# Layer norm on GpSimd, the evacuation of its transposes and one state cast on VectorE, in a gated-slot-attention layer

**Profiler page.** The page is one execution under the profiler, slowest core; times in us unless marked ns, Lnnn a source line. Parts: engine busy times, 40 slices in busy tenths (PEclk is TensorE's granted clock), DMA queues, the critical chain, the costliest instruction groups (busy, mean ns, idle before and its releaser), DMA issues.

```text
span 1932.5 us, 22975 instructions; the slowest of 8 cores (1925.9 to 1932.5 us)
## 1 busy us (share of the span) xinstructions
PE 1298.6 (67%) x8172; PEld 782.2 (40%) x8172; DVE 788.0 (41%) x1793; ACT 547.7 (28%) x1169; POOL 43.4 (2%) x80
## 2 busy tenths in 40 slices
PE   2406595866759586675958667595866759586674
PEld 1203262534426253442625344262534426253442
DVE  2234434354343435434343543434354343435433
ACT  1002332323233232323323232332323233232322
POOL 0000000000000000000000000000000000000000
PEclk9757596867859586785958678595867859586786
DMA  6770000000000000000000000000000000000000
GB/s 180 240 238 23 11 12 33 12 23 22 23 12 12 33 12 22 23 23 11 12 33 12 23 23 22 11 12 33 12 23 22 22 12 12 33 12 22 23 1 22
DMA packets 19135, 65.76 MB, mean 34 GB/s; under 512 B 2256, under 2 KB 3664, under 8 KB 19024
## 3 DMA queue, kind: packets, MB, share of 16 engines
q0 software_dynamic: 12736, 47.19, 7.0%
q1 hardware_dynamic: 6288, 17.12, 2.8%
HBM read 47.52 MB, written 16.78 MB: 33 GB/s over the span
## 4 chain that ended last, share of the span: by engine, by line
PE 52%; DVE 23%; ACT 10%; issue 7%; DMA 6%; DVEq 1%; ACTq 0%; SPq 0%; POOL 0%; POOLq 0%
PE pB L167 17%; PE pA L167 15%; PE pC L167 8%; PE pF L167 5%; DVE hv L828 3%; PE pD L167 3%; PE pE L167 2%; PE pT L172 2%; DVE lnscr L296 2%; ACT xn_bf L886 2%; DVE xn_bf L335 1%; DVE tmp L780 1%; DVE fstage L583 1%; DVE tmp L578 1%; DVE hv_bf L833 1%
## 5 line engine op out<-in xcount | busy, mean ns | idle before, releaser
L167 PE MATMUL pC<-wo_sb,xn_bf 128*128 128x512 bf16 x256 | 113.1, 622 | 57.9 <-ACT xn_bf L886 57.9
L167 PE MATMUL pA<-wrt_sb,fstage 128*128 128x512 bf16 x256 | 62.2, 387 | 70.3 <-DVE xtail L468 70.3
L788 ACT CAST hk_bf<-hk_sb 128x512 bf16<-128x512 f32 x32 | 19.7, 617 | 292.4 <-DVE hk_sb L784 285.2
L905 DVE TENSOR_TENSOR ob<-pC,fstage 128x512 f32<-128x512 f32 x32 | 22.1, 692 | 184.7 <-PE pC L167 184.7
L172 PE MATMUL pT<-identb_sb,xn_bf 128*128 128x128 bf16 x256 | 32.5, 306 | 91.9 <-DVE xnT L359 66.9
L172 PE MATMUL pT<-identb_sb,k_sb 128*128 128x128 bf16 x256 | 34.4, 280 | 76.0 <-ACT kT_sb L675 76.0
L492 DVE TENSOR_TENSOR Am_sb<-pD,mask_sb 128x512 bf16<-128x512 f32 x16 | 11.1, 692 | 179.7 <-PE pD L167 179.6
L167 PE MATMUL pD<-v_sb,spp 128*64 128x256 bf16 x64 | 19.6, 410 | 96.0 <-ACT o_bf L800 96.0
L167 PEld LDWEIGHTS pC<-wo_sb,xn_bf 128*128 128x128 bf16 x256 | 32.9, 138 | 118.9 <-issue 118.9
L507 DVE CAST l_hi<-t_l 128x512 bf16<-128x512 f32 x16 | 6.8, 427 | 181.8 <-ACT t_l L503 181.8
L167 PE MATMUL pF<-wo_sb,xn_bf 128*128 128x512 bf16 x256 | 78.1, 460 | 0.0
(11 more groups left out here) (163 smaller groups left out, 2677.5 us busy)
## 6 DMA issues: line engine op xcount, KB each, us to landing
out<-ob POOLq DMA_DIRECT2D x32, 512.0 KB, 2.9
xb<-x POOLq DMA_DIRECT2D x30, 512.0 KB, 4.3
stage<-wq POOLq DMA_DIRECT2D x2, 1024.0 KB, 8.5
fstage<-wq SPq DMA_DIRECT2D x2, 1024.0 KB, 8.2
fstage<-wk SPq DMA_DIRECT2D x2, 1024.0 KB, 6.9
stage<-wk POOLq DMA_DIRECT2D x2, 1024.0 KB, 6.3
fstage<-wv SPq DMA_DIRECT2D x2, 1024.0 KB, 6.5
stage<-wv POOLq DMA_DIRECT2D x2, 1024.0 KB, 6.9
```

The source lines that it names most:

```text
L167: e.matmul(out=o, lhsT=l, rhs=r, start=st, stop=sp),
L788: em("scalar", lambda e: e.copy(out=hk_bf[:], in_=hk_sb[:]), waits=[("V", val("V")), ("S", val("S"))], inc="S")
L905: em("vector", lambda e, b=bank, h2=h2, j=j, par=par: e.tensor_tensor(out=out_sb[par][:, h2 * 512:(h2 + 1) * 512], in0=b[:, 0:512], in1=fs ...
```

**Timings so far.**

| what | value |
|---|---|
| median of 2 runs | 1934.47 us (1933.68 to 1935.26) |
| profiled execution, its own time | 1933.98 us |
| profiled execution, span of the slowest core (core 4) | 1932.5 us |
| spans of the eight cores | 1925.9 to 1932.5 us |
| TensorE busy | 1298.6 us (67%) |
| VectorE busy | 788.0 us (41%) |
| ScalarE busy | 547.7 us (28%) |
| GpSimd busy, all of it DMA issues and four memsets | 43.4 us (2%) |
| chain that ended last: TensorE / VectorE / ScalarE / issue | 52% / 23% / 10% / 7% |
| mean granted TensorE clock, per core | 0.752 to 0.755 |

**Task.**

```python
xn = _layernorm(x, axis=-1)
x = x + attn(xn, Wq, Wk, Wv, Wf, g_norm_w, Wo) + ffn(xn, W_r, W_k, W_v, mu_r, mu_k)

# attn
q = silu(x @ Wq); k = silu(x @ Wk); v = x @ Wv
f = log_sigmoid(x @ Wf) / 8; s = 1 - exp(f)
# one step of the recurrence, 4 heads
hk = hk * exp(f_t) + k_t (x) s_t
p  = softmax(q_t * scale @ hk)
hv = hv * exp(f_t) + s_t (x) v_t
o_t = p @ hv
out = (rmsnorm(o) * g_norm_w) @ Wo
# ffn: x_prev is x one token earlier
r = sigmoid(mix(x, x_prev, mu_r) @ W_r.T)
k = mix(x, x_prev, mu_k) @ W_k.T
out = r * (square(relu(k)) @ W_v.T)
```

**Change tried.** Three edits. The normalisation itself (add the negative mean, multiply by the reciprocal deviation, two operations of 128x1024 a superchunk) goes from VectorE to GpSimd, with a semaphore G of its own. The four evacuations of its transposes go to VectorE, where two were on ScalarE. The cast of hk to bf16 goes from ScalarE to VectorE, right behind the update of hk.

```diff
-        sem_names = ("XIN", "XIN2", "WIN", "WIN2", "WC", "OUT0", "OUT1", "T", "V", "S")
+        sem_names = ("XIN", "XIN2", "WIN", "WIN2", "WC", "OUT0", "OUT1", "T", "V", "S", "G")
...
             for j in (0, 1):
                 c = 2 * sc + j
+                xi = xin_val[c]
                 co = 4 * j
-                em("vector", lambda e, c=c, j=j, co=co: e.tensor_scalar(
+                em("gpsimd", lambda e, c=c, j=j, co=co: e.tensor_scalar(
                     out=xn_bf[:, j * 1024:(j + 1) * 1024], in0=xb[c % 2][:],
                     scalar1=lnscr[:, co + 1:co + 2], scalar2=lnscr[:, co + 2:co + 3],
                     op0=ALU.add, op1=ALU.mult),
-                   waits=([("S", rstd_done), ("T", xnbf_free[0]), ("V", val("V"))]
-                          if j == 0 else ()), inc="V")
-            xn_done = val("V")
-            p0_state["xn_done"] = xn_done
+                   waits=([xi, ("S", rstd_done), ("V", var_done), ("T", xnbf_free[0])]
+                          if j == 0 else [xi]), inc="G")
+            p0_state["xn_done"] = ("G", val("G"))
...
-                    if r == 0:
+                    if evac_eng == "vector":
                         em("vector", lambda e, d=dst, b=bank: e.tensor_copy(
...
+            em("vector", lambda e: e.tensor_copy(out=hk_bf[:], in_=hk_sb[:]),
+               waits=[("V", val("V"))], inc="V")
+            hkbf_done[0] = val("V")
             reader(pF, "V")
-            em("scalar", lambda e: e.copy(out=hk_bf[:], in_=hk_sb[:]),
-               waits=[("V", val("V")), ("S", val("S"))], inc="S")
-            hkbf_done[0] = ("S", val("S"))
```

More of the change, by code:

```diff
@@ L286, in build_program @@
         hvbf_done = [0]
-        hkbf_done = [("S", 0)]
+        hkbf_done = [0]
         out_n = [0]
@@ L351, in emit_P0_trans @@
                         i = r * 4 + ii
-                        w = ([("V", xn_done), CONSTS] + bank_gates(bank)) if ii == 0 else ()
+                        w = ([xn_done, CONSTS] + bank_gates(bank)) if ii == 0 else ()
                         tr(bank[:, ii * 128:(ii + 1) * 128],
@@ L452, in emit_P @@
             em("vector", lambda e: e.tensor_copy(out=xnprevT[:, 1:2048], in_=xnT[:, 0:2047]),
-               waits=[("V", allw), CONSTS, ("S", xnT_doneS)])
+               waits=[("V", allw), CONSTS])
             em("vector", lambda e: e.tensor_copy(
@@ L616, in emit_R_ha @@
                     for ii in range(2):
-                        wi = ([hkbf_done[0]] if (h == 0 and ii == 0) else ())
+                        wi = ([("V", hkbf_done[0])] if (h == 0 and ii == 0) else ())
                         mm(pC[:, j * 256 + h * 64: j * 256 + h * 64 + 64],
```

**Effect.** New time over old: 0.9767, so faster.

| | before | after |
|---|---|---|
| median | 1934.88 us (8 runs) | 1889.52 us (9 runs) |
| ratio, 95% interval | | 0.9767 (0.9756 to 0.9778) |
| span of the slowest core in the profile | 1932.5 us | 1889.4 us |
| ScalarE busy | 547.7 us | 511.6 us |
| VectorE busy | 788.0 us | 789.0 us |

The kernel became 2.3% faster, 45.4 us.

What follows compares the result with a forecast made beforehand. Bound: waits between engines in the recurrence tails of 16 superchunks, where no engine is full. Savings of 1.9, 0.2 and 0.4 us sum to 2.5 us each, 40 us in all, less a few: 1899 us, range 1880 to 1924.

Steps and rivals of the forecast that it cites:

- a cast that waited at the head of ScalarE's queue: Recurrence tail: with the hk cast on VectorE, ScalarE fetches transposed o sooner and the projection starts 1.9 us earlier.
- The cast's own length: Other half of the superchunk: TensorE waits for the cast, 0.62 us on ScalarE, 0.43 us on VectorE: 0.2 us less.
- The normalisation off VectorE: Second chunk's tail: its 1.53 us on VectorE hold up the state update by some 0.25 us.
- The evacuations all on VectorE: With all four evacuations of xnT on VectorE, the transposes of o get free about 0.15 us earlier.
- GpSimd's price: Normalisation on GpSimd: two operations may take 2.9 us each without harm; the pair was estimated at 3.0 us.
- the way to a slower kernel: GpSimd needs 7 us per operation, transposes start 8.2 us late: 2017 us; slower by over 2% had chance 0.06.
- the few us taken off: Deduction from the 40 us sum for waits that move elsewhere and conflicts of GpSimd with VectorE.

**Why the prediction was right.**

The prediction was 1899 us, with a range of 1880 to 1924; 1889.5 us was measured, and the main mechanism forecast was the one that the runs showed.

**The main cause: a cast that waited at the head of ScalarE's queue.** In each superchunk (256 of the 4096 tokens, two chunks) ScalarE had to cast the state hk to bf16 before it could fetch the first chunk's transposed attention output, though the transposes had ended 1 us before the cast could start (1787.82 against 1788.84 us). Once the cast is out of the way, the output projection of the first chunk starts 1.92 us earlier in each of the 16 superchunks (the distance from the transposes falls from 3.85 to 1.93 us; 1.9 us was forecast). With the cast alone moved to VectorE the kernel took 1895.9 us, 36.5 us less than before (ratio 0.9811). With the cast left on ScalarE and merely placed behind the fetch it took 1903.7 us, 28.8 us less (ratio 0.9851). With everything changed but the cast it took 1929.8 us, 3.1 us less (ratio 0.9984). The Trainium skill says that the queues of ScalarE, VectorE and GpSimd are strictly first in, first out (PSUM — Partial Sum Buffer, Engine vs sequencer instructions). The trace agrees: the cast's 7.60 us of idle time before it ended with VectorE's hk, and the fetch started only behind it.

**The cast's own length.** In the other half of the superchunk TensorE waits for the cast itself; 0.2 us was forecast from 0.62 us on ScalarE against 0.43 us on VectorE, and the distance from the hk update to the next softmax fell by 0.23 us (2.52 to 2.29).

**The normalisation off VectorE.** 0.25 us was forecast for the update of the state hv that stood behind it; it came 0.22 us earlier (2.20 to 1.98 us behind the copy of o). The next limit is not far: the update then waits for TensorE's matmuls, which end 1.8 us behind the copy of o in both kernels.

**The evacuations all on VectorE.** 0.15 us was forecast for the second chunk's transposes of o, which wait for the banks that the evacuations free. The projection came 0.08 us earlier in ten of 12 superchunks (1.98 to 1.89 or 1.90 us behind the transposes). In the other two it came later, at 2.12 and 2.19 us, so that the mean is 0.04 us; the trace does not show why. In one superchunk read closely, the 8 transposes took 1.01 instead of 1.16 us, but the two fetches behind them follow each other on ScalarE, in 1.07 instead of 1.16 us, and the first starts no earlier in relation to its transposes (0.68 us behind their start before, 0.67 us after). So of the 0.15 us only what the pair of fetches saved came through.

**GpSimd's price.** The trace before had none, and the prediction went by a bound: 2.9 us for each operation would do no harm. One takes 1.19 us against 0.81 us on VectorE, and the transposes that need the pair are done 2.7 us before they are fetched. So the way to a slower kernel that was named, 7 us each, is far from what was measured. The Trainium skill's ratio of 1.96 (GPSIMD Engine Reference, section 3.1) is for a two-input add. Here, with one tensor and two values per partition, the ratio is 1.46 (1185 / 810 ns), and for this operation the measurement decides.

**What was mis-sized: the few us taken off, and the clock.** The forecast deducted about 4.5 us from a sum of 40 us for waits that move elsewhere and for conflicts of GpSimd with VectorE. No such loss shows: the terms of the sum came to 2.41 us a superchunk (0.23 + 1.92 + 0.22 + 0.04), 39 us in 16. TensorE's clock gave 0.46 us more, 7 us: the first projection lost 0.58 us (6.00 to 6.58 up to the next stage), the second won 1.04 us (6.21 to 5.17). The prediction had no term for the clock, and that it gave and did not take was luck. Without it the kernel would be at about 1897 us by this sum, 2.0% faster, on the border between the two outcomes that had the chances 0.54 (within 2%) and 0.40 (faster by more); the one with the smaller chance came.

**What stays open.** Only all edits together show the full 0.46 us: with the cast alone on VectorE the two projections took 0.13 us less, with the normalisation and the evacuations alone 0.06 us. The 0.27 us left over make 4.3 us in 16 superchunks, most of the 5.5 us by which the whole (45.1 us by the ratio) is more than its parts (36.5 + 3.1 us). The traces show how it adds up: the stretch from the second projection to the next superchunk is either long, 6.1 to 6.4 us, or short, 4.7 to 5.3 us. It is short in none of 12 superchunks before, in four with the normalisation and the evacuations alone, in eight with the cast alone moved or placed behind the fetch, and in ten with all edits. What decides which superchunk gets the higher clock in time was not tried.

**What to carry to other kernels.**

Look on each engine for an operation whose idle time is ended late by another engine, and ask what stands behind it in the queue with its input long ready. Here the cast's "7.60 <-DVE hk_sb", with the fetch right behind it, cost 2 us a superchunk, though ScalarE was busy for only 28% of the span. Move the waiting operation to the engine that makes its input, or simply behind the ready one; taking 1.53 us of work a superchunk off VectorE brought only 0.2 us, since the next wait stood right behind.

**What the runs showed of the hardware.**

- When a wait of 2 us went, matmuls that were not touched ran at another clock. In one superchunk before, the output projection of the first chunk got 0.70 and that of the second chunk 0.55 of the full clock (2.4 GHz); in one after, 0.63 and 0.68. The first eight of the 16 matmuls of the first projection ran at or near the lower level in both kernels (0.54 in 3.45 us and 0.50 in 3.57 us). Its last eight took 1.89 us at 1.00 before and 2.37 us at 0.80 after, so the rise came later in relation to its start; TensorE's wait ahead of it had shrunk from 2.75 to 0.88 us.
- The gain is not the same in every superchunk of a run: after the change the stretch from the second projection to the next superchunk took 4.72 to 5.31 us in ten of 12 superchunks and 6.34 and 6.39 us in two, where it was 6.10 to 6.29 us in all 12 before.
- A GpSimd operation on 128x1024 (f32 in, bf16 out, an addition and a multiplication with one value per partition each) takes 1185 ns, against 810 ns on VectorE. The two hv updates on VectorE that ran beside it took 0.86 us together, as they did without it before, so no conflict shows there.
